# AdaLN block on one core: new PSUM banks and a new order of the softmax steps in a hand-written tile pipeline

## The chip, the cores and the metric

The kernel runs on one core of a Trainium2 chip. The metric is the time of one execution on the device in microseconds; the kernel before took 4265.94 us, the median of 3 runs (4265.83 to 4268.75).

## The reference

Input `x` is 8 batches of 512 tokens of 128 numbers. Two blocks with adaptive layer norm are applied one after the other:

```python
h = _layernorm(x) * (1 + ca) + sa
x = x + ga * attention(h)            # 16 heads of 8, causal
h = _layernorm(x) * (1 + cb) + sb
x = x + gb * stack(h)                # six layers, below
```

and each of the six layers of the stack is

```python
x = attn_layer(shift_tokens(x), Wqkv, q_scale, k_scale, Wo) + x
x = ffn_layer(shift_tokens(x), ln_g, ln_b, W1, b1, W2, b2) + x
```

`attn_layer` has 16 heads of 64: q and k are normalised to length 1, scaled and rotated by position; every token looks at its own window of 32 tokens and at the window before it (a mask leaves at most 33 keys), with softmax; the heads are joined by `Wo`. `ffn_layer` is a layer norm, a product to twice 341 hidden numbers, `a * gelu(gate)`, and a product back to 128.

## The kernel before, in words

There are three stages: the first attention with its norms (`modulated_attention`), the six layers (`local_stack`), and the last residual (`last_residual`). The change lies in `local_stack`, whose unit numbers run from 0 to 47: one batch in one layer is one unit. Each unit has four tiles (`t` = 0 to 3) of 128 tokens. The engines run their own programs, each a loop over units with the tiles written out, and meet through counting semaphores.

TensorE's order is a list written out by hand, `jobs_of(t)`. One tile of that list holds jobs of several token tiles, as a software pipeline: `q`, `k`, `v` are products of this tile (line 457, six matmuls each); `tq`, `tk` transpose the rotated q and k of the tile before (line 472); `sim` is the scores of the tile before (line 485); `pt` transposes the exponentials of the tile two back (line 477) and `o` multiplies them with the values (line 497); `ot` transposes that result of three back (line 505) and `z` applies `Wo` to it (line 465). In between lies a "feed" of the feed-forward part: `m1` in tile 3 (mean, line 509), `m2` in tile 0 (variance, line 514), `y` in tile 2 (second product, line 530). Tile 1 has no feed and instead, at its end, the three parts of the hidden layer `h` (line 522).

The eight PSUM banks are given out in the same list. `slot_free` makes every job wait until all earlier users of its banks are taken: for each bank the last job in the list is looked up, and TensorE waits for its `taken` semaphore (for `q` and `k` for `squared` and `rot_read`). The user's engine raises it:

- ScalarE, in this order in a tile: square of `q` (line 565), copy of `tq` (587), square of `k` (565), copy of `tk` into `k_bd` (596, two halves), copy of `v` into `v_tok` (606), exponentials of `s` (610, raises `exp_ready`), in tiles 0 and 2 the rounding of half a unit's `xs` (550), copy of `ot` (620), the logarithm and exponential of the q and k norms (573, 575), copy of `pt` (628); then steps of the feed-forward norm (634 to 642) and in tile 1 Gelu (651) with its table load and the load back (653).
- VectorE: for q and k the sums of squares (696), products with the rotary tables (700, 714; the last of them frees the banks of `q` or `k`); mask (735, takes `sim`) and row maximum (739); the sum and reciprocal of the exponentials (743, 746); feed-forward steps (752, 756, 763, 771); the residual addition of `z` into `xT` (779, takes `z`); the division of `o` (787, takes `o`); in tile 1 the product with Gelu's result (797). In tile 1 it starts with line 684.
- GpSimd: the sum of the two rotary products (817), a Newton step for the norms (824 to 830), the normalisation (837), and the subtraction of the row maximum (865, raises `shifted`).
- SyncE issues the copies of the values into `v_bd` (370 to 378), which wait for `v` taken and for `o` of two tiles back, and at the end of a layer loads the next layer's weights.

`ot` waits for `q` to be squared and read by the rotation, since they share banks 0 and 1; `pt` waits for `exp_ready`; `sim` for `tk` and `tq` taken; `z` for `ot` taken; `o` for `pt` taken and for the copies into `v_bd`; `h` for the normalised input (`ff_xn`, line 771).

Of the kernel before, what the change touches and what calls it, by code (L numbers as in the profile page):

```python
# [137 lines left out]
def local_stack(nc, w, LAYERS, const_sb, xT, x_done, w_split, tables):  # L138
# [68 lines left out]
    with ExitStack() as ctx:  # L207
# [66 lines left out]
        def jobs_of(t):  # L274
            def tile(kind, back, *banks):
                d, tt = divmod(t - back, TILES)
                return (kind, d, tt), banks

            feed = {3: [(("m1", -1, 0), (1,))], 0: [(("m2", -2, 0), (1,))], 1: [], 2: [(("y", -2, 0), (1,))]}[t]
            hidden = [(("h", -2, j), H_BANKS[j]) for j in range(HC)] if t == 1 else []  # L280
            return [tile("q", 0, 0, 1), tile("tq", 1, 2, 3), tile("k", 0, 4, 5), tile("tk", 1, 6, 7),
                    tile("v", 0, 2, 3), tile("ot", 3, 0, 1), tile("sim", 1, 6, 7), tile("pt", 2, 2, 3), *feed,
                    tile("z", 3, 0), tile("o", 2, 4, 5), *hidden]

        JOBS = [job for t in range(TILES) for job, _ in jobs_of(t)]
        BANKS = [banks for t in range(TILES) for _, banks in jobs_of(t)]
# [39 lines left out]
        with nc.Block() as block:  # L326
# [210 lines left out]
            def _(act):  # L537
# [18 lines left out]
                def unit(u):  # L556
                    for t in range(TILES):
                        n = tiles_done(u, 0, t)
                        start = isinstance(u, int)
                        def square(a):  # L560

                            act.wait_ge(qk_ready[a], n)
                            if not (start and n < 2):
                                act.wait_ge(rot_done[a], n - 1)
                            act.activation(qk_sq[:, cols_of(a)], slot_of("qk"[a], 0, t), ACT.Square).then_inc(squared[a], 1)  # L565

                        def reciprocal_norm():

                            act.wait_ge(ss_ready, n)
                            if not (start and n < 3):  # L570
                                act.wait_ge(normed[1], n - 2)
                            r = rn[:, t % 2, :]
                            act.activation(r, ss[:, t % 2, :], ACT.Ln, scale=SS_SCALE).then_inc(rn_ready, 1)
                            act.wait_ge(rn_ready, 2 * n - 1)
                            act.activation(r, r, ACT.Exp, bias=rn_shift, scale=-0.5).then_inc(rn_ready, 1)

                        d1, t1 = divmod(t - 1, TILES)
                        d2, t2 = divmod(t - 2, TILES)
                        d3, t3 = divmod(t - 3, TILES)
                        if alive(u, 0):  # L580
                            square(0)
                        if alive(u, d1):

                            act.wait_ge(ready["tq"], n - 1)
                            if not (start and n < 4):
                                act.wait_ge(ready["sim"], n - 3)
                            act.activation(qT[:, t1 % 2, :], slot_of("tq", d1, t1), ACT.Copy).then_inc(taken["tq"], 1)
                        if alive(u, 0):
                            square(1)
                        if alive(u, d1):  # L590

                            act.wait_ge(ready["tk"], n - 1)
                            src = slot_of("tk", d1, t1).rearrange("p (c n) -> p c n", n=P)
                            for a in range(2):
                                rows = slice(a * DH, (a + 1) * DH)
                                last = act.activation(k_bd[rows, :, a, WIN + t1 * P:WIN + (t1 + 1) * P], src[rows, :, :], ACT.Copy)  # L596
                            last.then_inc(taken["tk"], 1)
                        if alive(u, 0):
                            par = t % 2

                            act.wait_ge(ready["v"], n)
                            if t1 and not (start and n < 2):
                                act.wait_ge(carry_in[t1 % 2], carry_count(u, d1, t1))
                            if not (start and n < 3):
                                act.wait_ge(vbd_in[par], spread_count(u, d2, t2))
                            act.activation(v_tok[:, par, :], slot_of("v", 0, t), ACT.Copy).then_inc(taken["v"], 1)
                        if alive(u, d2):

                            act.wait_ge(shifted, n - 2)
                            act.activation(s[:, t2 % 2, :], s[:, t2 % 2, :], ACT.Exp).then_inc(exp_ready, 1)  # L610
                        if t == 2 and alive(u, 1):
                            round_half(u, 1, 0)
                        if t == 0 and alive(u, 0) and alive(u, -1):
                            round_half(u, 0, 1)
                        if alive(u, d3):

                            act.wait_ge(ready["ot"], n - 3)
                            if not (start and n < 5):
                                act.wait_ge(ready["z"], n - 4)
                            act.activation(oT[:, :], slot_of("ot", d3, t3), ACT.Copy).then_inc(taken["ot"], 1)  # L620
                        if alive(u, 0):
                            reciprocal_norm()
                        if alive(u, d2):

                            act.wait_ge(ready["pt"], n - 2)
                            if not (start and n < 4):
                                act.wait_ge(ready["o"], n - 1)
                            act.activation(probT[:, :], slot_of("pt", d2, t2), ACT.Copy).then_inc(taken["pt"], 1)  # L628
                        if t == 3 and alive(u, -1):

                            act.wait_ge(taken["m1"], units_done(u, -1))
                            if alive(u, -2):
                                act.wait_ge(ready["m2"], units_done(u, -2))
                            act.activation(xc2[:, :], xc[:, :], ACT.Square).then_inc(ff_squared, 1)
                        if t == 0 and alive(u, -2):

                            act.wait_ge(taken["m2"], units_done(u, -2))
                            if alive(u, -3):
                                act.wait_ge(ff_xn, units_done(u, -3))
                            act.activation(rstd[:, :], var[:, :], ACT.Ln).then_inc(ff_rstd, 1)  # L640
                            act.wait_ge(ff_rstd, units_done(u, -2, 2, 0))
                            act.activation(rstd[:, :], rstd[:, :], ACT.Exp, scale=-0.5).then_inc(ff_rstd, 1)
                        if t == 1 and alive(u, -2):
                            for j in range(HC):
                                rows = min(P, HID - j * P)

                                act.wait_ge(ready["h"], units_done(u, -2, HC, j))
                                if j == 0 and alive(u, -3):
                                    act.wait_ge(ready["y"], units_done(u, -3))
                                gate = slot_of("h", -2, j)[0:rows, 512:512 + N]  # L650
                                act.activation(hid[0:rows, j, :], gate, ACT.Gelu,
                                               bias=column(b1, rows, layer_of(u, -2), HC + j)).then_inc(gelu_ready, 1)
                            act.preload_act_table_set(EXP_LN_SET)
# [4 lines left out]
            def _(dve):  # L658
# [17 lines left out]
                def unit(u):  # L676
                    start = isinstance(u, int)
                    for t in range(TILES):
# [48 lines left out]
                        if alive(u, d1):  # L727
# [9 lines left out]
                                              ALU.add).then_inc(taken["sim"], 1)  # L737
                            dve.wait_ge(taken["sim"], n - 1)
                            dve.tensor_reduce(mx[:, par, :], scores, AX.X, ALU.max).then_inc(max_ready, 1)  # L739
                        if alive(u, d2):  # L740

                            dve.wait_ge(exp_ready, n - 2)
                            dve.tensor_reduce(den[:, t2 % 2, 0, :], s[:, t2 % 2, :].rearrange("p (h k) -> p h k", h=HEADS),
                                              AX.X, ALU.add).then_inc(den_ready, 1)
                            dve.wait_ge(den_ready, 2 * (n - 2) - 1)
                            dve.reciprocal(den[:, t2 % 2, 1, :], den[:, t2 % 2, 0, :]).then_inc(den_ready, 1)
                        if t == 3 and alive(u, -1):

                            dve.wait_ge(ready["m1"], units_done(u, -1))
# [24 lines left out]
                        if alive(u, d3):  # L774

                            dve.wait_ge(ready["z"], n - 3)
                            for rows, first in ((LOW, 0), (HIGH, 1)):
                                x = columns_of(batch_of(u, d3), t3 * P + first, P, rows)
                                last = dve.tensor_tensor(x, slot_of("z", d3, t3)[rows, 0:P], x, ALU.add)  # L779
                            last.then_inc(taken["z"], 1)  # L780
                        if alive(u, d2):

                            dve.wait_ge(ready["o"], n)
# [875 lines left out]
```

## Time and profile before

| | |
|---|---|
| median of 3 runs | 4265.94 us |
| the profiled execution | 4265.83 us, span 4264.0 us |
| mean granted TensorE clock | 0.977 |
| TensorE matmul (PE) busy over the span | 3767.7 us, 88% |
| TensorE weight load (PEld) busy | 2925.5 us, 69% |
| VectorE (DVE) busy | 3279.2 us, 77% |
| ScalarE (ACT) busy | 2485.8 us, 58% |
| GpSimd (POOL) busy | 2734.9 us, 64% |

Busy time is the sum of an engine's instructions. A timeline row gives the start, the length, the engine and line, what is written from what, how many instructions were merged, and in brackets how long the engine had been idle and what released it. Neighbouring instructions of one engine can overlap by about a tenth of a microsecond, so the length of a chain is read from start to start. In the text below a tile begins with the start of its `q`.

### The profile page before, as it was taken

How to read it: one execution, taken by the hardware profiler on the slowest of the kernel's cores; microseconds unless marked ns; L12 is line 12 of the kernel's file. 1: busy time of each engine (PE TensorE's matmuls, PEld its weight loads, DVE VectorE, ACT ScalarE, POOL GpSimd, SP SyncE). 2: the span in 40 equal slices, each digit the busy share in tenths (PEclk: the TensorE clock that was granted, in tenths of full speed). 3: DMA queues.
4: the chain of work that ended last, by engine and by line, in shares of the span. 5: the costliest groups of instructions: out<-in, count | busy, mean ns of one | idle time of the engine just before them, and what ended most of it. 6: DMA issues, size and time to landing. Idle time of an engine off the chain costs nothing. (4 is left out here: it accounts for less than half of the span.)

```text
span 4264.0 us, 109635 instructions
## 1 busy us (share of the span) xinstructions
PE 3767.7 (88%) x42284; PEld 2925.5 (69%) x42284; DVE 3279.2 (77%) x4472; ACT 2485.8 (58%) x3301; POOL 2734.9 (64%) x2200
## 2 busy tenths in 40 slices
PE   5878887499998999998999989999899999999996
PEld 3555555377777777776777767777777777777774
DVE  3555555388887888887888878888888888788884
ACT  2555555266665666665666656666566666566663
POOL 2444443177776677766776767676767677667772
PEclk9999999699999999999999999999999999999998
DMA  1121110122223222223222232222322223222221
GB/s 40 38 71 69 69 58 17 57 69 58 66 54 89 60 71 54 61 69 85 60 60 58 63 87 66 58 60 55 90 68 62 55 64 84 66 60 63 58 57 60
DMA packets 157178, 267.01 MB, mean 63 GB/s; under 512 B 32062, under 2 KB 51644, under 8 KB 152380
## 3 DMA queue, kind: packets, MB, share of 16 engines
q1 hardware_dynamic: 157116, 266.19, 23.2%
q8 instruction: 38, 0.62, 0.1%
q14 instruction: 24, 0.20, 0.0%
HBM read 44.81 MB, written 26.21 MB: 17 GB/s over the span
## 5 line engine op out<-in xcount | busy, mean ns | idle before, releaser
L817 POOL TENSOR_TENSOR st_qk_rot<-st_qk_rot,st_qk_sq 128x1024 f32<-128x1024 f32 x384 | 920.7, 2402 | 864.6 <-DVE st_qk_sq L714 864.5
L457 PE MATMUL st_ps<-st_wqkv,st_xs 128*128 128x512 f32 x3456 | 958.3, 413 | 106.2 <-issue 36.3
L457 PEld LDWEIGHTS st_ps<-st_wqkv,st_xs 128*128 128x128 f32 x3456 | 613.3, 191 | 278.0 <-issue 134.2
L837 POOL TENSOR_TENSOR st_qk_rot<-st_qk_rot,st_rn 128x1024 f32<-128x1024 f32 x384 | 724.0, 1907 | 15.1
L565 ACT ACTIVATE st_qk_sq<-st_ps 128x1024 f32<-128x1024 f32 x384 | 394.1, 1026 | 540.7 <-PE st_ps L457 540.0
L696 DVE TENSOR_REDUCE st_nt<-st_qk_sq 128x16 f32<-128x1024 f32 x384 | 465.6, 1212 | 254.4 <-ACT st_qk_sq L565 254.4
L714 DVE TENSOR_TENSOR st_qk_sq<-st_ps,st_rot 128x512 f32<-128x512 f32 x768 | 490.2, 678 | 0.0
L700 DVE TENSOR_TENSOR st_qk_rot<-st_ps,st_rot 128x1024 f32<-128x1024 f32 x384 | 465.8, 1213 | 8.9 <-PE st_ps L472 8.9
L1444 DVE TENSOR_REDUCE at_nmx<-at_s 128x1 f32<-128x512 f32 (+3 forms) x512 | 238.0, 487 | 297.6 <-PE at_s L1094 296.8
L472 PE MATMUL st_ps<-consts_sb,st_qk_rot 128*128 128x128 f32 x3072 | 402.2, 274 | 29.8 <-DVE st_hid L797 16.9
L472 PEld LDWEIGHTS st_ps<-consts_sb,st_qk_rot 128*128 128x128 f32 x3072 | 355.9, 141 | 95.8 <-DVE st_hid L797 36.7
L465 PEld LDWEIGHTS st_ps<-st_oT,st_wo 128*128 128x128 f32 x3072 | 369.0, 192 | 68.3 <-issue 67.6
L1270 ACT ACTIVATE at_probT<-at_t 128x512 f32<-128x512 f32 (+1 forms) x384 | 201.6, 526 | 335.7 <-PE at_t L1113 335.7
L596 ACT ACTIVATE st_k_bd<-st_ps 64x1024 f32<-64x1024 f32 x384 | 389.2, 1014 | 3.3 <-PE st_ps L472 1.1
L865 POOL TENSOR_TENSOR st_s<-st_s,st_mx 128x1024 f32<-128x1024 f32 x192 | 384.3, 2001 | 6.1 <-DVE st_mx L739 6.1
L485 PE MATMUL st_ps<-st_k_bd,st_qT 128*32 128x128 f32 x12288 | 377.1, 275 | 2.9 <-ACT st_k_bd L596 2.9
L497 PE MATMUL st_ps<-st_v_bd,st_probT 128*32 128x128 f32 x12288 | 375.2, 274 | 1.3 <-ACT st_probT L628 1.3
L465 PE MATMUL st_ps<-st_oT,st_wo 128*128 128x128 f32 x3072 | 374.3, 275 | 0.3 <-ACT st_oT L620 0.3
L522 PE MATMUL st_ps<-st_xc,st_w 128*128 128x512 f32 (+1 forms) x576 | 272.0, 624 | 90.7 <-DVE xT_sb L779 82.7
L485 PEld LDWEIGHTS st_ps<-st_k_bd,st_qT 128*32 128x32 f32 x12288 | 325.4, 110 | 36.3 <-issue 31.9
L497 PEld LDWEIGHTS st_ps<-st_v_bd,st_probT 128*32 128x32 f32 x12288 | 323.7, 110 | 24.5 <-issue 1.5
L1528 POOL TENSOR_TENSOR at_qs<-at_q,consts_sb 128x512 fp32r<-128x512 f32 x128 | 132.9, 1055 | 293.5 <-DVE at_q L1395 269.2
(141 smaller groups left out, 6641.4 us busy)
## 6 DMA issues: line engine op xcount, KB each, us to landing
st_v_bd<-st_v_tok SPq DMA_DIRECT2D x1152, 128.0 KB, 2.4
st_v_bd<-st_v_tok SPq DMA_DIRECT2D x672, 64.0 KB, 2.1
wqkv_parts<-at_w_parts SPq DMA_DIRECT2D x18, 1024.0 KB, 4.6
st_wqkv<-wqkv_parts SPq DMA_DIRECT2D x18, 1024.0 KB, 5.6
at_w_raw<-in_wqkv SPq DMA_DIRECT2D x18, 512.0 KB, 5.1
rotary_tables<-at_rot SPq DMA_DIRECT2D x6, 512.0 KB, 3.3
st_rot<-rotary_tables SPq DMA_DIRECT2D x24, 128.0 KB, 2.4
st_wo<-in_wo SPq DMA_DIRECT2D x6, 512.0 KB, 4.3
```

The source lines that it names most:

```text
L457: last = pe.matmul(out[:, c * 512:(c + 1) * 512], xs[:, x_part, t * P:(t + 1) * P], rhs, start=(n == 0), stop=(n == len(PASSES) - 1))
L465: last = pe.matmul(out[:, 0:P], wo[:, c, :], oT[:, c * P:(c + 1) * P], start=(c == 0), stop=(c == IC - 1))
L472: last = pe.transpose(out[:, c * P:(c + 1) * P], src[:, c * P:(c + 1) * P], ident)
L485: last = pe.matmul(out[g * WIN:(g + 1) * WIN, c * P:(c + 1) * P], qT[:, par, c * P + g * WIN:c * P + (g + 1) * WIN], k_bd[:, c, :, key:key ...
L497: last = pe.matmul(out[g * WIN:(g + 1) * WIN, c * P:(c + 1) * P], probT[:, c * P + g * WIN:c * P + (g + 1) * WIN], v_bd[:, par, g, :, c * ...
L565: act.activation(qk_sq[:, cols_of(a)], slot_of("qk"[a], 0, t), ACT.Square).then_inc(squared[a], 1)
L596: last = act.activation(k_bd[rows, :, a, WIN + t1 * P:WIN + (t1 + 1) * P], src[rows, :, :], ACT.Copy)
L696: dve.tensor_reduce(nt[:, 2 + par, heads], qk_sq[:, cols].rearrange("p (h d) -> p h d", d=DH), AX.X, ALU.add).then_inc(ss_sum, 1)
L700: dve.tensor_tensor(qk_rot[:, cols].rearrange("p (h d) -> p h d", d=DH), slot_of("qk"[a], 0, t).rearrange("p (h d) -> p h d", d=DH), rot[: ...
L714: last = dve.tensor_tensor(dst[:, :, g, :], src[:, :, 1 - g, :], sines.unsqueeze(1).to_broadcast([P, HEADS, DH // 2]), ALU.mult)
L817: pool.tensor_tensor(qk_rot[:, cols], qk_rot[:, cols], qk_sq[:, cols], ALU.add).then_inc(rot_done[a], 1)
L837: pool.tensor_tensor(view, view, rn[:, par, heads_of(a)].unsqueeze(2).to_broadcast([P, HEADS, DH]), ALU.mult).then_inc(normed[a], 1)
```

## The change

Three things are changed, all in `local_stack`. In TensorE's list `pt` is put before `sim`; `pt` moves from banks 2 and 3 to 6 and 7, `sim` from 6 and 7 to 2 and 3, the feed from bank 1 to bank 7, and `z` from bank 0 to bank 6. On ScalarE the exponentials come before the copy of `v`, and the logarithm and exponential of the norms (`reciprocal_norm`) come after the copy of `pt`. On VectorE the sum and reciprocal of the exponentials come after the residual addition of `z`. The instructions themselves are the same.

```diff
--- before.py
+++ after.py
@@ -276,11 +276,11 @@
                 d, tt = divmod(t - back, TILES)
                 return (kind, d, tt), banks
 
-            feed = {3: [(("m1", -1, 0), (1,))], 0: [(("m2", -2, 0), (1,))], 1: [], 2: [(("y", -2, 0), (1,))]}[t]
+            feed = {3: [(("m1", -1, 0), (7,))], 0: [(("m2", -2, 0), (7,))], 1: [], 2: [(("y", -2, 0), (7,))]}[t]
             hidden = [(("h", -2, j), H_BANKS[j]) for j in range(HC)] if t == 1 else []
             return [tile("q", 0, 0, 1), tile("tq", 1, 2, 3), tile("k", 0, 4, 5), tile("tk", 1, 6, 7),
-                    tile("v", 0, 2, 3), tile("ot", 3, 0, 1), tile("sim", 1, 6, 7), tile("pt", 2, 2, 3), *feed,
-                    tile("z", 3, 0), tile("o", 2, 4, 5), *hidden]
+                    tile("v", 0, 2, 3), tile("ot", 3, 0, 1), tile("pt", 2, 6, 7), tile("sim", 1, 2, 3), *feed,
+                    tile("z", 3, 6), tile("o", 2, 4, 5), *hidden]
 
         JOBS = [job for t in range(TILES) for job, _ in jobs_of(t)]
         BANKS = [banks for t in range(TILES) for _, banks in jobs_of(t)]
@@ -595,6 +595,10 @@
                                 rows = slice(a * DH, (a + 1) * DH)
                                 last = act.activation(k_bd[rows, :, a, WIN + t1 * P:WIN + (t1 + 1) * P], src[rows, :, :], ACT.Copy)
                             last.then_inc(taken["tk"], 1)
+                        if alive(u, d2):
+
+                            act.wait_ge(shifted, n - 2)
+                            act.activation(s[:, t2 % 2, :], s[:, t2 % 2, :], ACT.Exp).then_inc(exp_ready, 1)
                         if alive(u, 0):
                             par = t % 2
 
@@ -604,10 +608,6 @@
                             if not (start and n < 3):
                                 act.wait_ge(vbd_in[par], spread_count(u, d2, t2))
                             act.activation(v_tok[:, par, :], slot_of("v", 0, t), ACT.Copy).then_inc(taken["v"], 1)
-                        if alive(u, d2):
-
-                            act.wait_ge(shifted, n - 2)
-                            act.activation(s[:, t2 % 2, :], s[:, t2 % 2, :], ACT.Exp).then_inc(exp_ready, 1)
                         if t == 2 and alive(u, 1):
                             round_half(u, 1, 0)
                         if t == 0 and alive(u, 0) and alive(u, -1):
@@ -618,14 +618,14 @@
                             if not (start and n < 5):
                                 act.wait_ge(ready["z"], n - 4)
                             act.activation(oT[:, :], slot_of("ot", d3, t3), ACT.Copy).then_inc(taken["ot"], 1)
-                        if alive(u, 0):
-                            reciprocal_norm()
                         if alive(u, d2):
 
                             act.wait_ge(ready["pt"], n - 2)
                             if not (start and n < 4):
                                 act.wait_ge(ready["o"], n - 1)
                             act.activation(probT[:, :], slot_of("pt", d2, t2), ACT.Copy).then_inc(taken["pt"], 1)
+                        if alive(u, 0):
+                            reciprocal_norm()
                         if t == 3 and alive(u, -1):
 
                             act.wait_ge(taken["m1"], units_done(u, -1))
@@ -737,13 +737,6 @@
                                               ALU.add).then_inc(taken["sim"], 1)
                             dve.wait_ge(taken["sim"], n - 1)
                             dve.tensor_reduce(mx[:, par, :], scores, AX.X, ALU.max).then_inc(max_ready, 1)
-                        if alive(u, d2):
-
-                            dve.wait_ge(exp_ready, n - 2)
-                            dve.tensor_reduce(den[:, t2 % 2, 0, :], s[:, t2 % 2, :].rearrange("p (h k) -> p h k", h=HEADS),
-                                              AX.X, ALU.add).then_inc(den_ready, 1)
-                            dve.wait_ge(den_ready, 2 * (n - 2) - 1)
-                            dve.reciprocal(den[:, t2 % 2, 1, :], den[:, t2 % 2, 0, :]).then_inc(den_ready, 1)
                         if t == 3 and alive(u, -1):
 
                             dve.wait_ge(ready["m1"], units_done(u, -1))
@@ -778,6 +771,13 @@
                                 x = columns_of(batch_of(u, d3), t3 * P + first, P, rows)
                                 last = dve.tensor_tensor(x, slot_of("z", d3, t3)[rows, 0:P], x, ALU.add)
                             last.then_inc(taken["z"], 1)
+                        if alive(u, d2):
+
+                            dve.wait_ge(exp_ready, n - 2)
+                            dve.tensor_reduce(den[:, t2 % 2, 0, :], s[:, t2 % 2, :].rearrange("p (h k) -> p h k", h=HEADS),
+                                              AX.X, ALU.add).then_inc(den_ready, 1)
+                            dve.wait_ge(den_ready, 2 * (n - 2) - 1)
+                            dve.reciprocal(den[:, t2 % 2, 1, :], den[:, t2 % 2, 0, :]).then_inc(den_ready, 1)
                         if alive(u, d2):
 
                             dve.wait_ge(ready["o"], n)
```

## Rows read from the trace of the kernel before

**Rows 1.** Busy time in one unit; columns: stretch, length, PE, PEld, DVE, ACT, POOL, clock, DMA.
```profile
2003.45:2072.49 69.04, 65.00 (x798) 51.40 (x799) 59.11 (x76) 43.93 (x54) 50.57 (x41) 1.00 0.26 66
```

**Rows 2.** View of waits: who waited for whom, total us, times, longest.
```profile
PE st_ps L522 <- DVE xT_sb L779: 82.7, 46, 3.3
```

**Rows 3.** Line 684, once a unit: min/median/max ns, first to last start.
```profile
L684 DVE SCALAR_TENSOR_TENSOR st_xc<-st_xc,st_ln_g,st_rstd x48: 744/1787/1819, 961.0 to 4218.8; 128x512 f32<-128x512 f32 x48
```

**Rows 4.** Timeline, all engines, tile 0: start us, us, engine, line, shapes [idle before].
```profile
2003.45 1.67 PE L457 MATMUL st_ps<-st_wqkv,st_xs 128*128 128x512 f32 x6 [0.40 <-DVE xT_sb L779]
...
2008.34 2.04 ACT L596 ACTIVATE st_k_bd<-st_ps 64x1024 f32<-64x1024 f32 x2
2008.74 1.28 DVE L714 TENSOR_TENSOR st_qk_sq<-st_ps,st_rot 128x512 f32<-128x512 f32 x2
...
2010.12 1.06 PE L505 MATMUL st_ps<-consts_sb,st_o 128*128 128x128 f32 x8 [0.47 <-issue]
2010.41 1.03 ACT L606 ACTIVATE st_v_tok<-st_ps 128x1024 f32<-128x1024 f32 x1
...
2011.11 1.96 PE L485 MATMUL st_ps<-st_k_bd,st_qT 128*32 128x128 f32 x64
2011.33 1.05 ACT L610 ACTIVATE st_s<-st_s 128x1024 f32<-128x1024 f32 x1
...
2012.28 0.41 ACT L550 ACTIVATE st_xs<-xT_sb 128x256 fp32r x1
...
2012.58 1.02 ACT L620 ACTIVATE st_oT<-st_ps 128x1024 f32<-128x1024 f32 x1
...
2013.00 1.09 PE L477 MATMUL st_ps<-consts_sb,st_s 128*128 128x128 f32 x8
...
2013.92 1.02 PE L514 MATMUL st_ps<-st_xc,consts_sb 128*128 128x512 f32 x2
...
2014.12 1.02 ACT L628 ACTIVATE st_probT<-st_ps 128x1024 f32<-128x1024 f32 x1
...
2014.79 1.95 PE L465 MATMUL st_ps<-st_oT,st_wo 128*128 128x128 f32 x16
...
2016.24 0.23 POOL L824 TENSOR_TENSOR st_nt<-st_rn 128x32 f32<-128x32 f32 x1
2016.35 1.21 DVE L743 TENSOR_REDUCE st_den<-st_s 128x16 f32<-128x1024 f32 x1
...
2018.31 0.58 DVE L779 TENSOR_TENSOR xT_sb<-st_ps,xT_sb 64x128 f32 x2
...
2018.92 1.22 DVE L787 TENSOR_TENSOR st_o<-st_ps,st_den 128x1024 f32<-128x1024 f32 x1
...
2018.94 1.67 PE L457 MATMUL st_ps<-st_wqkv,st_xs 128*128 128x512 f32 x6 [0.33 <-DVE xT_sb L779]
```

**Rows 5.** Timeline, all engines, end of tile 1.
```profile
2033.52 0.50 DVE L771 TENSOR_SCALAR st_xc<-st_xc,st_ln_b 128x512 f32<-128x512 f32 x1
...
2034.73 5.41 PE L522 MATMUL st_ps<-st_xc,st_w 128*128 128x512 f32 x12 [1.67 <-DVE xT_sb L779]
```

**Rows 6.** Timeline, all engines, tile 2 and the start of tile 3.
```profile
2039.89 1.65 PE L457 MATMUL st_ps<-st_wqkv,st_xs 128*128 128x512 f32 x6
...
2045.37 2.04 ACT L596 ACTIVATE st_k_bd<-st_ps 64x1024 f32<-64x1024 f32 x2
...
2050.80 2.74 PE L530 MATMUL st_ps<-st_hid,st_w 128*128 128x512 f32 x6
...
2053.38 1.95 PE L465 MATMUL st_ps<-st_oT,st_wo 128*128 128x128 f32 x16
...
2057.18 1.66 PE L457 MATMUL st_ps<-st_wqkv,st_xs 128*128 128x512 f32 x6
```

**Rows 7.** Timeline, start of the next unit.
```profile
2072.49 1.65 PE L457 MATMUL st_ps<-st_wqkv,st_xs 128*128 128x512 f32 x6 [0.40 <-DVE xT_sb L779]
```

**Rows 8.** Line 320, the loop: queue records of the weight-load side, ns, start.
```profile
L320 PEldq COMPARE_BRANCH  x1: 213/213/213, 2071.4 to 2071.4; - x1
```

## The prediction

> **What bounds the kernel now.** I read the granted clock and the busy times first. In the stretch from 2003.45 to 2072.49 us, one whole unit of the middle stage, the clock is 1.00, the level of 2.4 GHz, and TensorE is busy 65.00 of 69.04 us, VectorE 59.11, GpSimd 50.57 and ScalarE 43.93 [rows 1]. So TensorE is nearly full, and the time of a unit is the length of its in-order row of jobs plus its gaps. Line 684 runs once a unit, 48 times, from 961.0 to 4218.8 us [rows 3]; whatever a unit gains or loses counts about 48 times.
>
> The view of waits says which gap is large: the hidden layer `h` waits 82.7 us in total for the last VectorE step of the `z` tile, line 779, 46 times [rows 2], since both need bank 0. The timeline says where the others are. Tile 0 starts with `q` at 2003.45 and tile 1 with `q` at 2018.94, 0.33 us after the row before it ended, again behind line 779, which ends at 2018.89 [rows 4]. `h` starts at 2034.73 after a gap of 1.67 [rows 5]. Tile 3 starts at 2057.18 with no gap [rows 6], the next unit at 2072.49 after 0.40 [rows 7]. So the tiles last 15.49, 20.95, 17.29 and 15.31, together 69.04.
>
> The reader should see one more thing in the timeline: `ot` comes 6.67 us into tile 0 and releases nothing that waits; `sim` follows at 7.66, `pt` at 9.55, and no large gap lies in that part [rows 4]. That is the part that is turned round.
>
> **The change, costed.** I count each tile from the start of its `q`.
>
> The new banks. `q` (0, 1) now waits only for the old `ot`, long taken. The gaps of 0.33 and 0.40 and that of 1.67 go, unless something else is late. The steps behind them: `z` to the next `q` is 3.80 where there is no gap (2053.38 to 2057.18) [rows 6], and 4.15 in tile 0 [rows 4]; the difference, 0.35, is the gap with its issue. `m1`, `m2`, `y` (bank 7) and `z` (bank 6) now share a slot with `pt`, so they wait for line 628, the copy that empties `pt`. Before, `m2` in bank 1 waited for line 620 only.
>
> The new order on ScalarE. The copy of `tk` (line 596) starts at 4.89 in tile 0 and the next instruction 2.07 later [rows 4]. That was line 606 and becomes line 610: the exponentials start at 6.96 instead of 7.88 and end after 1.05, at 8.01. `pt` needs them. A wait that ends costs 0.05 (line 779 to `q`) to 0.10 (line 714 to `ot`) [rows 4]; I take 0.07 here, so `pt` starts at 8.08. But it is now next behind `ot`, whose 0.99 are over at 7.66 in tile 0. TensorE stands idle there, and everything else is queued behind it in its one row: `sim`, feed, `z`, `o`. That is the price of the swap.
>
> The first chain, through TensorE: `pt` 8.08, then 0.99 for transposes that start from rest (2010.12 to 2011.11), 1.89 for `sim` (2011.11 to 2013.00): 10.96. `sim` itself needs `v` taken. Line 606 starts 0.95 after the exponentials, at 7.91, and ends at 8.94, just under 9.07. Then the feed 0.87 (2013.92 to 2014.79), and `z` with `o` 3.80 [rows 4, 6].
>
> The second chain, through ScalarE, holds the feed: exponentials 6.96, `v` +0.95 = 7.91, the next +0.92, in tiles 0 and 2 the rounding of `xs` +0.30 (line 550 to line 620), line 620 +0.92 (as from line 606 to line 610 now), line 628 1.02, and 0.08. With rounding that is 11.15, without it 10.85 [rows 4].
>
> The sums. Tile 3: 10.96 + 0.87 + 3.80 = 15.63, before 15.31: +0.32. Tile 0: max(10.96, 11.15) + 0.87 + 3.80 = 15.82, before 15.49: +0.33. Tile 1 has no feed and no rounding (10.85 < 10.96): 10.96 + 3.80 = 14.76, there `h` starts, before 15.79; with the 5.16 from `h` to the next `q` (2034.73 to 2039.89) 19.92, before 20.95: -1.03 [rows 5, 6]. Tile 2 starts with ScalarE late behind the table load for Gelu: line 596 at 5.48 [rows 6], so the second chain ends at 5.48 + 2.07 + 0.95 + 0.92 + 0.30 + 0.92 + 1.02 + 0.08 = 11.74, the first at 8.67 + 2.88 = 11.55; with `y` 2.58 (2050.80 to 2053.38) and 3.80 that is 18.12, before 17.29: +0.83. It also had no gap to give back. Together +0.45 us a unit, 48 times: +22 us.
>
> What costs nothing, and its cover. VectorE's sum and reciprocal (lines 743, 746) now stand behind line 779. In tile 0 `z` lands at 12.02 + 1.95 = 13.97; line 779 0.58, then 1.25 and about 0.25, line 787 1.22: done at 17.3, or 1.5 into the next tile (before: 1.2) [rows 4]. The next to need it are `k` (its banks) at 2.3 and VectorE itself, when the square of `q` is ready at about 2.7. With that cover of 1.2 gone it would cost tile by tile. It is used up only in tile 1, where line 684 (1.79, [rows 3]) comes first: line 714 and `ot` move from 6.5 to 6.9, still before 8.08. `h` also needs line 771, which ended 0.7 before `h` (2034.02) [rows 5]; it stood behind lines 743 and 746 and is freed from them, but `sim` comes 1.4 later; I get about 14.1, against 14.76. The reciprocal norm's two instructions go behind line 628, to about 11.5; GpSimd asks for them at 12.79 [rows 4], so they are hidden by 1.3. The queue of SyncE waits for `v` taken and for the last `o`; the last is `o`, so its copies into `v_bd` only move with the tile.
>
> **Bounds.** From below: if the hold of `pt` cost nothing, the unit would lose 0.35 + 1.67 + 0.40 = 2.42. From above: if no gap were given back, it would gain 0.45 + 0.35 + 0.40 + 1.03 = 2.23. I take the middle because both holds are reached by adding durations of instructions that all stand in the rows. What no row gives is the gap at the unit's edge, 0 to 0.40; I take 0 since the loop's branch of the weight-load side is recorded at 2071.4 (213 ns) [rows 8], well before the `q` of 2072.49, so it was through before line 779 released. The Trainium skill, "Advanced Engine Details and Errata" (Sequencer Loop, Control Flow Timing), lets a sequencer go on reading and queueing while the engine works and gives about 108 ns for a compare-and-branch; the row has twice that, and if all of it stayed bare at the page's figure the sum would be +27 us instead of +22.
>
> The profiled execution took 4265.83 us round a span of 4264.0, 0.1 under the median of 4265.94. 4265.83 + 22 = 4288.
>
> **Rivals.**
> 1. The edge of the unit keeps its 0.40: it is the loop's own cost and not line 779's. For it: it is longer than the 0.33 inside a unit, though the same line is named [rows 4, 7]. Then +0.85 a unit, 4307.
> 2. The second chain does not bind, because ScalarE passes from one copy to the next a little faster than the rows of single steps say. Tiles 0 and 2 are 0.19 shorter each: +0.07 a unit, 4269. For it: the lead is only 0.2 us over five steps. Against: each step is a row of its own.
> 3. Faster, by one mechanism: the results of the exponentials reach TensorE when `ot` is through (7.66 instead of 8.08 or earlier). All four tiles hang on that instant, so each 0.1 of it is worth 0.4 a unit. From 0.11 earlier it is a draw, from 0.16 a gain of over 0.2%; with the hold wholly gone -2.42 a unit, 4150. For it: TensorE's named gaps are real. Against: the copy of `tk` ends at 6.93 and cannot begin before its transposes. The Trainium skill, "Perfetto Trace Analysis" (Optimization Strategy), says to find the gaps of the most contended engine and make what ends them come sooner; that is done here, and by that rule alone the time is this one.
> 4. `h` is not freed: line 771 comes as late as line 779 did, as VectorE runs late after `sim`. Then tile 1 gains nothing: +1.48 a unit, 4337. Against it: 0.6 us of room in my count.
>
> **How the numbers follow.** About 0.2%, 8.5 us, is what a measurement of this kernel tells from no change; it is 0.18 a unit. Chances: my forecast (+0.2 to +0.7 a unit, 4275 to 4299) 0.48; rival 1 0.15; rival 2 0.17; rival 3 0.12; rival 4 0.08. Slower: 0.44 + 0.15 + 0.08 = 0.67; same: 0.04 + 0.17 = 0.21; faster 0.12. The range 4264 to 4314 leaves out rivals 3 and 4.
>
> **What would show it.** In the changed kernel's timeline: `pt` starts about 8.1 into tiles 0, 1 and 3 and 8.7 into tile 2, after a gap of 0.4 to 0.8 behind line 610 (right), or without a gap (rival 3); `m2` at 11.1 and `y` at 11.7 behind line 628, or at 11.0 and 11.5 behind `sim` (rival 2); `q` without a gap, at the edge too (else rival 1); `h` at 14.8 (else rival 4). Tile lengths 15.8, 19.9, 18.1, 15.6. The prediction is wrong if these starts are off by as little as 0.1, since losses of 1.48 and a gain of 1.03 a unit stand against each other, or if GpSimd, with less slack in tile 1, comes late with the normalised `q` and `k`.

## The result, and the profile after

The changed kernel takes 4340.39 us (median of 4 runs, 4337.48 to 4353.66), the kernel before beside it 4267.34. The ratio is 1.0172, 95% interval 1.0145 to 1.0199: slower by 1.7%. The forecast was 4288 in a range of 4264 to 4314; the sign was right and the size was not, and the time lies outside the range. Times of runs are medians; one execution of the kernel of run 7 took 5544.51 us at a mean granted clock of 0.645 and is left out of its median.

The view of busy times of one unit of the changed kernel (line 684 starts a new one every 70.97 us):

```profile
2009.72:2080.69 70.97, 65.74 (x803) 51.52 (x799) 61.02 (x76) 44.14 (x54) 50.74 (x41) 1.00 0.25 64
```

The clock is 1.00 here as before, and a unit takes 70.97 us instead of 69.04 [rows 1]: +1.93, where +0.45 was forecast. The two units round each of the five layer starts, where TensorE waits for weights, are as long as before or up to 1.0 shorter (the first two last 149.90 and 149.90, from line 684 to line 684), so it counts 38 times at most and not 48. The span of the profiled executions grew by 67.4, from 4264.0 to 4331.4, which is 35 times 1.93.

| tile | before | forecast | after | off by |
|---|---|---|---|---|
| 0 | 15.49 | 15.82 | 15.97 | +0.15 |
| 1 | 20.95 | 19.92 | 20.92 | +1.00 |
| 2 | 17.29 | 18.12 | 18.27 | +0.15 |
| 3 | 15.31 | 15.63 | 15.81 | +0.18 |

The timeline of a tile 3 of the changed kernel:

```profile
2009.72 1.66 PE L457 MATMUL st_ps<-st_wqkv,st_xs 128*128 128x512 f32 x6
...
2017.87 1.07 PE L477 MATMUL st_ps<-consts_sb,st_s 128*128 128x128 f32 x8 [0.68 <-ACT st_s L601]
...
2018.87 1.95 PE L485 MATMUL st_ps<-st_k_bd,st_qT 128*32 128x128 f32 x64
...
2020.81 1.12 PE L509 MATMUL st_ps<-xT_sb,consts_sb 128*128 x2
...
2021.77 1.95 PE L465 MATMUL st_ps<-st_oT,st_wo 128*128 128x128 f32 x16
...
2025.53 1.66 PE L457 MATMUL st_ps<-st_wqkv,st_xs 128*128 128x512 f32 x6
```

`pt` starts 8.15 into the tile after a gap of 0.68 behind the exponentials (line 601 now), where 8.08 was forecast; `q` follows `o` with no gap, and so it does at the edge of the unit: that gap of 0.40 [rows 7] was line 779's after all. In tile 0 the chain through ScalarE binds as forecast:

```profile
2030.41 2.04 ACT L596 ACTIVATE st_k_bd<-st_ps 64x1024 f32<-64x1024 f32 x2
...
2032.48 1.06 ACT L601 ACTIVATE st_s<-st_s 128x1024 f32<-128x1024 f32 x1
...
2033.56 1.03 ACT L610 ACTIVATE st_v_tok<-st_ps 128x1024 f32<-128x1024 f32 x1
...
2033.68 1.06 PE L477 MATMUL st_ps<-consts_sb,st_s 128*128 128x128 f32 x8 [0.42 <-ACT st_s L601]
...
2034.79 1.02 ACT L620 ACTIVATE st_oT<-st_ps 128x1024 f32<-128x1024 f32 x1
2035.69 1.03 ACT L626 ACTIVATE st_probT<-st_ps 128x1024 f32<-128x1024 f32 x1
...
2036.77 1.12 PE L514 MATMUL st_ps<-st_xc,consts_sb 128*128 128x512 f32 x2
...
2041.50 1.65 PE L457 MATMUL st_ps<-st_wqkv,st_xs 128*128 128x512 f32 x6
```

The exponentials start at 6.95 and the copy of `pt` (now line 626) ends at 11.19; `m2` starts at 11.24 (forecast 11.15). Compare [rows 4], where the copy of `v` stands at 6.96 and nothing on TensorE waits. The end of tile 0 and tile 1, which begins at 2041.50, all engines:

```profile
2037.74 1.95 PE L465 MATMUL st_ps<-st_oT,st_wo 128*128 128x128 f32 x16
...
2039.92 0.59 DVE L772 TENSOR_TENSOR xT_sb<-st_ps,xT_sb 64x128 f32 x2
...
2042.14 1.23 DVE L787 TENSOR_TENSOR st_o<-st_ps,st_den 128x1024 f32<-128x1024 f32 x1
...
2043.29 2.48 DVE L684 SCALAR_TENSOR_TENSOR st_xc<-st_xc,st_ln_g,st_rstd 128x512 f32<-128x512 f32 x1
2043.31 1.91 POOL L865 TENSOR_TENSOR st_s<-st_s,st_mx 128x1024 f32<-128x1024 f32 x1
...
2045.68 1.21 DVE L696 TENSOR_REDUCE st_nt<-st_qk_sq 128x16 f32<-128x1024 f32 x1
...
2047.94 1.27 DVE L714 TENSOR_TENSOR st_qk_sq<-st_ps,st_rot 128x512 f32<-128x512 f32 x2
...
2049.32 1.06 PE L505 MATMUL st_ps<-consts_sb,st_o 128*128 128x128 f32 x8 [1.65 <-issue]
...
2050.55 2.39 POOL L817 TENSOR_TENSOR st_qk_rot<-st_qk_rot,st_qk_sq 128x1024 f32<-128x1024 f32 x1
...
2051.40 1.58 DVE L707 TENSOR_SCALAR st_ss<-st_nt 128x32 f32<-128x32 f32 x1
...
2056.47 0.48 DVE L764 TENSOR_SCALAR st_xc<-st_xc,st_ln_b 128x512 f32<-128x512 f32 x1
...
2057.26 5.41 PE L522 MATMUL st_ps<-st_xc,st_w 128*128 128x512 f32 x12 [0.25 <-DVE st_xc L764]
...
2062.42 1.65 PE L457 MATMUL st_ps<-st_wqkv,st_xs 128*128 128x512 f32 x6
```

Here is the largest part of the miss. `ot` starts at 7.82 into the tile, forecast 6.9, before 6.47. It waits for line 714, which is late because VectorE only begins its sum of squares at 4.18. VectorE was in line 684, recorded from 1.79 on, for 2.48 us. The division before it (line 787) ran until 2043.37; by then GpSimd had begun its subtraction (line 865, 2043.31). That ends at 2045.22 and line 684 at 2045.77. Line 707, an instruction of 0.32 in the other tiles, takes 1.58 and ends at 2052.98 with GpSimd's line 817 (2052.94). The step that frees `h` (line 764, before 771) ends at 2056.95 and `h` starts at 15.76, as late as before [rows 5]. The same place in the kernel before, where tile 1 begins at 2018.94:

```profile
2017.54 3.77 POOL L837 TENSOR_TENSOR st_qk_rot<-st_qk_rot,st_rn 128x1024 f32<-128x1024 f32 x2
...
2020.06 1.79 DVE L684 SCALAR_TENSOR_TENSOR st_xc<-st_xc,st_ln_g,st_rstd 128x512 f32<-128x512 f32 x1
...
2021.26 2.36 POOL L865 TENSOR_TENSOR st_s<-st_s,st_mx 128x1024 f32<-128x1024 f32 x1
```

Here line 684 starts while GpSimd is still in line 837, which ends at 2021.31, and ends at 2021.85. Now it is line 865 that is long, 2.36 where it took 1.91 above.

### The profile page after: what moved, and what is told of

The parts are those of the page before. It is cut to its first block and busy times, and to the rows that moved or that the text cites. A ratio compares the mean times of both kernels' runs of the same rounds, so it can differ in the third digit from the quotient of the medians.

```text
span 4331.4 us, 109584 instructions
## 1 busy us (share of the span) xinstructions
PE 3791.1 (88%) x42284; PEld 2925.6 (68%) x42284; DVE 3346.0 (77%) x4472; ACT 2494.9 (58%) x3301; POOL 2742.1 (63%) x2200
## 5 line engine op out<-in xcount | busy, mean ns | idle before, releaser
L472 PEld LDWEIGHTS st_ps<-consts_sb,st_qk_rot 128*128 128x128 f32 x3072 | 355.8, 141 | 94.2 <-DVE st_hid L797 36.5
L865 POOL TENSOR_TENSOR st_s<-st_s,st_mx 128x1024 f32<-128x1024 f32 x192 | 368.8, 1921 | 9.8 <-DVE st_mx L739 9.8
L735 DVE TENSOR_TENSOR st_s<-st_ps,consts_sb 128x1024 f32<-128x1024 f32 x192 | 234.5, 1222 | 148.3 <-PE st_ps L485 148.3
```

The lines of the kernel that those rows point to most:

```text
L472: last = pe.transpose(out[:, c * P:(c + 1) * P], src[:, c * P:(c + 1) * P], ident)
```

## The experiments

Eleven kernels ran, one of them twice. Each diff is cut to its core, `...` stands for what is left out.

**1. VectorE's part alone, in the kernel before.** Edit, all the rest as before:

```diff
 dve.tensor_reduce(mx[:, par, :], scores, AX.X, ALU.max).then_inc(max_ready, 1)
-dve.tensor_reduce(den[:, t2 % 2, 0, :], ...)
-dve.reciprocal(den[:, t2 % 2, 1, :], den[:, t2 % 2, 0, :]).then_inc(den_ready, 1)
...
 last.then_inc(taken["z"], 1)
+dve.tensor_reduce(den[:, t2 % 2, 0, :], ...)
+dve.reciprocal(den[:, t2 % 2, 1, :], den[:, t2 % 2, 0, :]).then_inc(den_ready, 1)
```

> The kernel before with one part of the change alone: VectorE's sum and reciprocal of the exponentials behind the residual addition of z; list, banks and ScalarE's order stay. Theory P (the gaps behind line 779 are only as long as VectorE's order makes them, and the loss of the change comes from the held pt and from line 684 waiting for GpSimd): z is taken 1.45 us earlier, q follows without a gap (-0.35 in tile 0, -0.40 at the edge of the unit), h starts at about 14.4 into tile 1 instead of 15.8; about -2.1 us a unit, some 4167 us, ratio 0.976. Rival R (VectorE is the bound of a tile, so what is taken from one place of its row comes back in another): within 0.3% of the kernel before. If line 684 misses its turn against GpSimd here too, tile 1 gains nothing: about 4220.

Measured: 4206.61 us, ratio 0.9863 (0.9846 to 0.9879): faster, but by 59 us and not by the 98 of theory P. The gaps in front of `q` are gone (tile 0 15.09, tile 3 14.91), but tile 1 is 20.79, with `h` at 15.6. The timeline of that tile, which begins at 2070.10:

```profile
2071.89 1.51 DVE L684 SCALAR_TENSOR_TENSOR st_xc<-st_xc,st_ln_g,st_rstd 128x512 f32<-128x512 f32 x1
...
2072.80 2.36 POOL L865 TENSOR_TENSOR st_s<-st_s,st_mx 128x1024 f32<-128x1024 f32 x1
...
2080.04 4.70 POOL L817 TENSOR_TENSOR st_qk_rot<-st_qk_rot,st_qk_sq 128x1024 f32<-128x1024 f32 x2
...
2083.61 1.41 DVE L764 TENSOR_SCALAR st_xc<-st_xc,st_ln_b 128x512 f32<-128x512 f32 x1
...
2085.73 5.41 PE L522 MATMUL st_ps<-st_xc,st_w 128*128 128x512 f32 x12 [1.12 <-DVE xT_sb L772]
```

Line 684 is 1.51 long and ends at 2073.40, 0.55 after GpSimd's line 837 (2072.85). Line 764, a step of 0.48 in the changed kernel, takes 1.41 and ends at 2085.02, just behind line 817 (2084.74); line 779 (here 772) stands behind it and `h` waits for that. So tile 1 gained next to nothing, which the expectation had priced at 4220, and mostly by another instruction (line 764) than the one that it named; line 684 made only `ot` late, 6.85 against 6.47.

**2. VectorE's and ScalarE's part, without TensorE's list.** Edit of the changed kernel:

```diff
-tile("v", 0, 2, 3), tile("ot", 3, 0, 1), tile("pt", 2, 6, 7), tile("sim", 1, 2, 3), *feed,
-tile("z", 3, 6), tile("o", 2, 4, 5), *hidden]
+tile("v", 0, 2, 3), tile("ot", 3, 0, 1), tile("sim", 1, 6, 7), tile("pt", 2, 2, 3), *feed,
+tile("z", 3, 0), tile("o", 2, 4, 5), *hidden]
```

The feed goes back to bank 1.

> The changed kernel with TensorE's list and the banks put back; the orders of ScalarE and VectorE stay as changed. Theory P: pt stands behind sim again, so the earlier exponentials hold nothing and the later copy of v is taken at about 9.0, before pt needs its banks at 9.55: as fast as the run with VectorE's part alone, within 0.3%, some 4167 us. Rival: the new order on ScalarE itself costs (copy of v and reciprocal norm late): over 0.5% slower than that run.

Measured: 4216.25 us, 0.9879 (0.9863 to 0.9896), 0.2% behind run 1, and the intervals overlap, as expected. ScalarE's order costs little when `pt` is behind `sim`: tile 2 is 0.11 longer, tile 3 0.06. From here to the changed kernel only the list and its banks differ: 4216 to 4340, +124 us. That is the price of `pt` before `sim` with the shared banks, the late `ot` of tile 1 included.

**3 and 4. Line 684 left out, in both kernels.**

```diff
-   dve.scalar_tensor_tensor(xc, xc, ln_g, rstd, ALU.mult, ALU.mult).then_inc(ff_gain, 1)
+   dve.sem_inc(ff_gain, 1)
...
-   dve.tensor_scalar(xc, xc, 0.5, ln_b, ALU.mult, ALU.add).then_inc(ff_xn, 1)
+   dve.tensor_scalar(xc, xc, 0.0, ln_b, ALU.mult, ALU.add).then_inc(ff_xn, 1)
```

The norm's product is then missing and its last step multiplies by 0, so both kernels compute something else than the reference; they serve for their times alone.

> The changed kernel without VectorE's line 684 (the product with gain and root in the feed-forward norm is left out, only its semaphore is raised, and line 764 multiplies by 0 so that the numbers stay small). Theory P (line 684 of 2.48 us, most of it a wait for GpSimd, makes ot and h late in tile 1): ot back from 7.8 to 6.5, pt at 8.15, h at about 14.9 instead of 15.76: tile 1 some 0.9 shorter, 48 units, about -42 us, ratio to the changed kernel 0.990, 4298 us. Rival R (h is late because sim is late and VectorE's work behind it is long): tile 1 shortens by 0.2 at most, -10 us.

> The kernel before with the same step left out, as the yardstick. Theory P: ot moves by 0.1 in tile 1, h still waits for line 779; VectorE's row behind it moves up by 0.1 to 0.5: 0 to -24 us, 4243 to 4267, that is less than half of what the changed kernel gains by it. Rival R: the two kernels gain the same.

Measured: 4303.85 (1.0085, 1.0069 to 1.0102), 36.5 us below the changed kernel, and 4247.92 (0.9958, 0.9945 to 0.9971), 17.5 below the kernel before. The changed kernel gains twice as much. Tile 1 of the first, which begins at 2035.45:

```profile
2041.86 1.06 PE L505 MATMUL st_ps<-consts_sb,st_o 128*128 128x128 f32 x8 [0.21 <-issue]
...
2043.62 1.06 PE L477 MATMUL st_ps<-consts_sb,st_s 128*128 128x128 f32 x8 [0.69 <-ACT st_s L601]
...
2050.36 5.42 PE L522 MATMUL st_ps<-st_xc,st_w 128*128 128x512 f32 x12
```

`ot` at 6.41, `pt` at 8.17, `h` at 14.91, the tile 20.09 long. The forecast had 14.76 and 19.92. So with line 684 gone the forecast of tile 1 holds, but for the 0.15 that every tile was off.

**5 and 6. One step of ScalarE's order taken back, in the changed kernel.** Run 5:

```diff
-act.activation(s[:, t2 % 2, :], s[:, t2 % 2, :], ACT.Exp).then_inc(exp_ready, 1)
 act.activation(v_tok[:, par, :], slot_of("v", 0, t), ACT.Copy).then_inc(taken["v"], 1)
+act.activation(s[:, t2 % 2, :], s[:, t2 % 2, :], ACT.Exp).then_inc(exp_ready, 1)
```

> The changed kernel with the exponentials put back behind the copy of v. Theory P (pt is next behind ot and waits only for the exponentials, so every tile moves with them): they end at 8.93 instead of 8.01, pt starts 0.9 later in tiles 0, 2 and 3 and about 0.35 later in tile 1, where ot is late too: +3 us a unit, ratio to the changed kernel 1.033, about 4485 us. Rival (TensorE catches up behind pt, since the feed waits for ScalarE anyway): under +1 us a unit, below 4390.

Measured: 4541.36 us, 1.0633 (1.0593 to 1.0673). `pt` starts at 9.06 in tiles 0, 1 and 3, the tiles are 16.66, 20.99, 18.96 and 16.67 where undisturbed, +2.3 a unit where 3 were expected. The time still came out above the expected 4485: the rest of the loss came from the clock, which I had not forecast. Busy times in a tile 1 of this kernel that was 23.30 long:

```profile
2345.19:2354.00 8.81, 7.27 (x46) 5.82 (x42) 8.69 (x10) 6.74 (x7) 8.49 (x7) 1.00 0.42 104
2354.00:2355.50 1.50, 1.23 (x7) 1.26 (x8) 1.50 (x2) 1.04 (x2) 1.50 (x1) 0.64 0.00 0
2355.50:2357.00 1.50, 1.50 (x23) 1.09 (x25) 1.50 (x3) 0.88 (x1) 0.41 (x1) 0.50 0.00 0
```

The ninth number is the granted clock: 1.00, then 0.64 and 0.50, the level of 1.2 GHz. The timeline there:

```profile
2354.27 1.81 PE L477 MATMUL st_ps<-consts_sb,st_s 128*128 128x128 f32 x8 [0.88 <-ACT st_s L610]
...
2356.01 2.81 PE L485 MATMUL st_ps<-st_k_bd,st_qT 128*32 128x128 f32 x64
```

`sim` takes 2.81 instead of 1.96 and `pt` 1.81 instead of 1.06. Before it fell TensorE had stood idle for 0.93 ahead of `ot` and 0.88 ahead of `pt`. Tile 2 was hit most: behind the same gap of 1.48 ahead of `pt` it is 18.96 long in 18 units of 46 and some 20.6 in the other 28, with a granted clock of 0.50 in part of it.

Run 6:

```diff
+reciprocal_norm()
 act.activation(probT[:, :], slot_of("pt", d2, t2), ACT.Copy).then_inc(taken["pt"], 1)
-reciprocal_norm()
```

> The changed kernel with the reciprocal norm put back in front of the copy of pt (line 626). Theory P (the copy of pt holds feed and z through the shared banks 6 and 7, so ScalarE's row counts): the copy ends 0.4 to 0.5 later in tiles 0, 2 and 3, and in tile 1 it then waits for VectorE's line 707 too (11.5 into the tile), so z comes 1.6 later and h some 1.3: +2.6 us a unit, ratio 1.029, about 4465 us. Rival (the banks of feed and z do not bind): within 0.3% of the changed kernel.

Measured: 4438.20 us, 1.0397 (1.0364 to 1.0429). Timeline of a tile 3, from 2045.92:

```profile
2054.06 1.06 PE L477 MATMUL st_ps<-consts_sb,st_s 128*128 128x128 f32 x8 [0.68 <-ACT st_s L601]
...
2056.26 1.00 ACT L628 ACTIVATE st_probT<-st_ps 128x1024 f32<-128x1024 f32 x1
...
2057.46 1.12 PE L509 MATMUL st_ps<-xT_sb,consts_sb 128*128 x2 [0.45 <-ACT st_probT L628]
```

`m1` starts at 11.54, behind the copy of `pt` (line 628 here), instead of 11.09: 0.45 later, as expected. The banks of feed and `z` do bind. The whole is less than the expected 4465, as tile 1 grew by 0.7, not 1.3: line 684 is 2.00 long there and line 707 comes earlier than I had taken.

**7 and 8. The last step of the feed-forward norm on ScalarE,** in the changed kernel and in run 1.

```diff
-   dve.tensor_scalar(xc, xc, 0.5, ln_b, ALU.mult, ALU.add).then_inc(ff_xn, 1)
+   act.activation(xc, xc, ACT.Identity, bias=ln_b, scale=0.5).then_inc(ff_xn, 1)
```

> The changed kernel with the last step of the feed-forward norm (0.5 times plus ln_b, line 764 on VectorE) done on ScalarE, which is idle there. Theory P: h, at 15.76 in tile 1, then waits only for the o before it: about 15.5; line 684 still makes ot late: -0.3 us a unit, -14 us, ratio 0.997. Rival (h is late because of that step alone): h at 14.9, -42 us, 0.990.

Measured: 4327.4 us, 1.0131 (1.0103 to 1.0158), as theory P said. It was run once more for the timeline:

> The same kernel as the changed one with the norm's last step on ScalarE, for a profile at full clock. Theory P: in tile 1 ot stays at 7.8, h starts at about 15.5 right behind o.

Measured: 4325.32 us, one run. `ot` at 7.84, `h` at 15.46 right behind `o`, tile 1 20.59 long. So `ff_xn` held `h` by 0.3; the other 0.56, down to the 14.90 of run 10, came by way of the late `ot`.

> The kernel before with VectorE's sum and reciprocal late and the same step on ScalarE. In the run with the first of these alone h starts 15.6 into tile 1 and not at 14.4, behind line 764, which takes 1.41 instead of 0.48 and ends with GpSimd's line 817. Theory P (a VectorE instruction that works in SBUF alone waits for the GpSimd instruction that is running): without line 764 on VectorE h starts at about 14.5, -1.1 us a unit, -53 us against that run, ratio to the kernel before 0.974, about 4154 us. Rival (h is held by z taken or by the newton steps on GpSimd): no faster than 4200.

Measured: 4160.10 us, 0.9747 (0.9719 to 0.9775). Tile 1, from 2043.99:

```profile
2050.86 1.06 PE L505 MATMUL st_ps<-consts_sb,st_o 128*128 128x128 f32 x8 [0.67 <-issue]
...
2055.80 0.71 ACT L646 ACTIVATE st_xc<-st_xc,st_ln_b 128x512 f32<-128x512 f32 x1
...
2058.44 5.42 PE L522 MATMUL st_ps<-st_xc,st_w 128*128 128x512 f32 x12
```

The step ends on ScalarE 12.5 into the tile and `h` starts at 14.45 without a gap, the tile is 19.58 long. `ot` is still at 6.87.

**9 and 10. Line 684 taken off VectorE with all work kept.** GpSimd multiplies the centred `x` by the root, and ScalarE's step takes half the gain as its scale; the gain is halved once, at the start. The diff is against the kernels of runs 8 and 7.

```diff
-   dve.scalar_tensor_tensor(xc, xc, ln_g, rstd, ALU.mult, ALU.mult).then_inc(ff_gain, 1)
+   pool.tensor_tensor(xc, xc, rstd, ALU.mult).then_inc(ff_gain, 1)
-   act.activation(xc, xc, ACT.Identity, bias=ln_b, scale=0.5).then_inc(ff_xn, 1)
+   act.activation(xc, xc, ACT.Identity, bias=ln_b, scale=half_ln_g).then_inc(ff_xn, 1)
```

> The run with VectorE's sum late and the norm's last step on ScalarE, and now line 684 taken off VectorE too: GpSimd multiplies the centred x by the root, ScalarE's last step takes the halved gain as its scale. Theory P (line 684 holds VectorE until GpSimd's running instruction ends, and ot waits for VectorE): ot in tile 1 back from 6.87 to 6.4, tile 1 from 19.58 to 19.1, about -22 us, 4138 us, ratio to the kernel before 0.970. Rival (the extra 1.3 us on GpSimd make the normalised q of the next tile late): slower than 4165.

Measured: 4139.21 us, 0.9699 (0.9684 to 0.9713): the fastest of all, 3% under the kernel before. Tile 1, from 2242.15:

```profile
2246.72 1.29 POOL L840 TENSOR_TENSOR st_xc<-st_xc,st_rstd 128x512 f32<-128x512 f32 x1
...
2248.55 1.06 PE L505 MATMUL st_ps<-consts_sb,st_o 128*128 128x128 f32 x8 [0.23 <-issue]
...
2256.12 5.42 PE L522 MATMUL st_ps<-st_xc,st_w 128*128 128x512 f32 x12
```

`ot` at 6.40, `h` at 13.97, the tile 19.18. GpSimd's new 1.29 us lengthened no tile.

> The same two moves in the changed kernel, all work kept. Theory P: as in the run that left line 684 out, ot at 6.4, pt at 8.15 and h at 14.9 in tile 1, tile 1 20.1 instead of 20.92: -41 us, about 4299 us, ratio to the kernel before 1.0075; what remains over the kernel before is the hold of pt in four tiles. Rival (line 684 was only a part of a VectorE that is full): over 4325.

Measured: 4303.95 us, 1.0094 (1.0076 to 1.0113). Tiles 15.96, 20.11, 18.24 and 15.82: `ot` at 6.41, `pt` at 8.16, `h` at 14.90 in tile 1. Leaving line 684 out (run 3) and moving it away give the same time, 4304, so the 36 us are what it did to VectorE. Its own work would not have done it: behind the division, from 1.87 on, the 0.74 of its shortest record would end at 2.61 (an estimate), and VectorE's next step needs the square of `q`, which ends at 2.70. No run left it in its place and moved line 865 instead.

Runs 9 and 10 are also the cleanest pair for the list: with no wait of lines 684 and 764 on either side, the list with its banks and ScalarE's order cost 4303.95 - 4139.21 = 165 us, more than the 124 above.

**11. VectorE's order taken back, in the changed kernel** (12 was the second run of 7).

```diff
 dve.tensor_reduce(mx[:, par, :], scores, AX.X, ALU.max).then_inc(max_ready, 1)
+dve.tensor_reduce(den[:, t2 % 2, 0, :], ...)
+dve.reciprocal(den[:, t2 % 2, 1, :], den[:, t2 % 2, 0, :]).then_inc(den_ready, 1)
...
 last.then_inc(taken["z"], 1)
-dve.tensor_reduce(den[:, t2 % 2, 0, :], ...)
-dve.reciprocal(den[:, t2 % 2, 1, :], den[:, t2 % 2, 0, :]).then_inc(den_ready, 1)
```

> The changed kernel with VectorE's sum and reciprocal put back in front of the feed-forward steps. Theory P (h in tile 1 waits for VectorE's line of ff_xn, nobody else waits for z early, since q no longer does): ff_xn 1.45 later, h at about 17.2 instead of 15.76, the other tiles unchanged: +1.4 us a unit, about 4407 us, ratio 1.033. Rival (with the new banks VectorE's order does not matter): within 0.3% of the changed kernel.

Measured: 4466.63 us, 1.0458 (1.0435 to 1.0481), 60 above the expected 4407. `h` starts at 17.5, where 17.2 was expected, tile 1 is 22.64 long and the others are unchanged; in about half of the units (25 of 46) tile 1 is longer still, by 0.9 to 1.6, each time with a granted clock of 0.50 in part of it. This is `h` in one of them:

```profile
2333.10 7.11 PE L522 MATMUL st_ps<-st_xc,st_w 128*128 128x512 f32 x12 [2.53 <-DVE st_xc L771]
```

After an idle time of 2.53 the same twelve matmuls take 7.11 instead of 5.41.

## Why the prediction was wrong, point by point

- **The gaps in front of `q`.** Right: all gone, at the edge of the unit too (rival 1 is out).
- **The hold of `pt` behind the exponentials.** Right: 8.15 against 8.08, 8.73 against 8.67 in tile 2, and run 5 moves all that follows with them. Rival 3 is out.
- **The second chain.** Right: `m2` at 11.24, `y` at 11.82 (forecast 11.15, 11.74); run 6 lengthens it by hand. Rival 2 is out.
- **Tile 1, line 684.** This step failed. I wrote that VectorE's cover "is used up only in tile 1, where line 684 (1.79, [rows 3]) comes first: line 714 and `ot` move from 6.5 to 6.9, still before 8.08". I had taken 1.79 as the duration of an instruction. It is mostly a wait. The view of one line, which gives min/median/max in ns, for lines 684, 764 and 714 of the changed kernel:

```profile
L684 DVE SCALAR_TENSOR_TENSOR st_xc<-st_xc,st_ln_g,st_rstd x48: 744/2482/2500, 964.8 to 4286.0; 128x512 f32<-128x512 f32 x48
```

```profile
L764 DVE TENSOR_SCALAR st_xc<-st_xc,st_ln_b x48: 477/477/617, 978.0 to 4291.2; 128x512 f32<-128x512 f32 x48
```

```profile
L714 DVE TENSOR_TENSOR st_qk_sq<-st_ps,st_rot x768: 673/678/684, 831.0 to 4236.9; 128x512 f32<-128x512 f32 x192
```

and for the first two of run 1:

```profile
L684 DVE SCALAR_TENSOR_TENSOR st_xc<-st_xc,st_ln_g,st_rstd x48: 784/1504/1630, 967.7 to 4160.5; 128x512 f32<-128x512 f32 x48
```

```profile
L764 DVE TENSOR_SCALAR st_xc<-st_xc,st_ln_b x48: 477/1412/1425, 979.4 to 4165.8; 128x512 f32<-128x512 f32 x48
```

The same instruction has a median of 1.787 before [rows 3], 2.482 after and 1.504 in run 1, at a minimum of 744 ns. In all three kernels it ends 0.55 (median) behind the end of a GpSimd instruction that was running when it started, mostly line 837 before and in run 1, line 865 in the changed kernel. In the changed kernel the division of `o` ended at 1.87 in the tile instead of 1.20, 0.06 us after line 865 had begun, and line 684 had to let its 1.91 us pass. The cover itself was mis-summed too: I had the division done at 1.5 into the tile. `z` started 0.19 later than in my sum, and line 779 (here 772) began 0.23 behind the end of `z`, a wait that the sum left out. Line 865 began at 1.81, so by my own times line 684 would have kept its turn.

So line 684 starts 0.67 later in the tile than before (1.79 for 1.12) and is 0.69 longer; it ends 1.36 later, and `ot` starts 1.35 later, where I had 0.4. `ot` became the bound of tile 1, and `ff_xn` came late too. Runs 3 and 10 give 0.83 and 0.81 of tile 1's missing 1.00 back. The warning was in the row that I quoted: min 744, median 1787 [rows 3].

The Trainium skill, "SBUF — State Buffer" (SBUF: two separate sides), says that VectorE, with two SBUF inputs or in a two-port mode, and GpSimd share a port pair that the one who starts first holds for its whole instruction; with two SBUF inputs that is so only against a GpSimd instruction that reads SBUF, as lines 837 and 865 do. The traces agree: line 684, with two inputs in SBUF, stretches (744 to 2500 ns), and so does line 764, from SBUF to SBUF (477 to 1425 ns), though no row names its mode. Line 714, with one of its inputs in PSUM, takes 673 to 684 ns all 768 times, 289 of them started beside a running GpSimd instruction.
- **The other 0.15 to 0.18 a tile.** A term mis-sized, 0.63 a unit. From the end of the exponentials to `pt` it takes 0.14 and not 0.07. The job behind `sim` starts 0.05 later than `pt` did behind it, and the first full-width job behind `sim` takes 0.10 more (in tile 0 `m2` to `z` is 0.97 instead of 0.87 [rows 4], in tile 1 `z` to `o` 1.98 instead of 1.88). In the tiles with a feed, `z` to the next `q` gives 0.04 back (3.76 for 3.80). I had priced `sim` by the row in which `pt` followed it.
- **Rival 4** had the time right, 4337, and the place, `h` at 15.8, by luck; its mechanism, VectorE late because `sim` is late, was not the one: with line 684 gone and `sim` still at 9.15, `h` started at 14.90. With chance 0.08 it stood outside the range.
- **The bounds.** The upper one, +2.23 a unit, held; the range left it out, as its own terms looked safe.
- **The count.** +0.45 times 48 should have been times 38 at most, which makes the forecast 4283 and no better.

The parts together: VectorE's part alone is worth -59 us, and the new list with its banks costs 124 on top of run 2, or 165 (ScalarE's order included) once no port wait is left on either side. What the list was to free, `q` and `h` waiting for `z`, VectorE's order frees by itself: in run 8 neither waits.

## What to carry to other kernels

Where minimum and median of one instruction lie far apart, the median may be mostly a wait: ask what ends it, and whether a shift of some tenths of a microsecond makes it miss its turn. Before giving a waiting job new banks, see whether the releasing step can simply come earlier on its own engine. A job moved to the front of an in-order engine brings the wait for its operand with it, and everything behind pays.

## What the runs showed of the hardware that was not expected

An instruction's recorded length contains its wait: line 684 has medians of 1787, 2482 and 1504 ns at a minimum of 744. Gaps of 0.93 and 0.88 us ahead of `ot` and `pt`, or of 1.48 ahead of `pt` (run 5), or one of 2.53 ahead of `h` (run 11), were followed by a granted clock of 0.50 in some units and not in others: the 64 matmuls of `sim` took 2.81 us instead of 1.96. So part of the losses of runs 5 and 11 is the clock's. For run 5, which took 4541, an estimate: its undisturbed tiles are 2.31 a unit longer. Times 38, or times 47 as in run 6 (98 us for 2.09 a unit), that is 88 to 109 on 4340, or 4428 to 4449; the rest is the clock's. Such a loss is more than the sum of its gaps. ScalarE starts the copy of `v` 1.08 after the exponentials in the changed kernel, while in the kernel before it starts the rounding or the copy of `ot` 0.95 after them; the cause stays open.
